# Layer 1 mixed attention: the feature softmax as POOL shift, one ScalarE exponential per 640 columns, VectorE sums

## The edit

POOL adds the negated maxima (broadcast over the 128 features) to `qk` into `e`, 640 columns of one token tile at a time, one such operation ahead of its rotary work and one between the two halves of it. ACT then takes one exponential of 640 columns in place instead of five of 128 with a bias and an accumulated sum. DVE sums all ten blocks of a group in one reduction before it inverts them. `tops` now waits for POOL's additions instead of ACT's exponentials.

```diff
+                def shift(n, t):
+                    pool.wait_ge(top_ready, QT * n + t + 1)
+                    if t == 0:
+                        after(pool, decayed, n)
+                    nc.gpsimd.tensor_tensor(e[:, t, :, :], qk[:, t, :, :],
+                                            top[:, t * HB:(t + 1) * HB].unsqueeze(2).broadcast_to([P, HB, EH]),
+                                            ALU.add).then_inc(shifted, 1)
+
                 for n in range(NG):
+                    shift(n, 0)
                     pool.wait_ge(q_read, QT * (n + 1))
...                  (the two halves of rsin = qk * sin)
+                    shift(n, 1)
                     after(pool, tt_done, NTT * (n - 1) + 3 if n else 0)
...                  (src = qk * cos, then src = src + rsin, which counts up rotated)
                 def softmax_exps(n, t):
-                    act.wait_ge(top_ready, QT * n + t + 1)
-                    if t == 0:
-                        after(act, decayed, n)
-                        after(act, inv_ready, n)
-                    for h in range(HB):
-                        at = t * HB + h
-                        last = nc.scalar.activation(e[:, t, h, :], qk[:, t, h, :], ACT.Exp, bias=top[:, at:at + 1],
-                                                    accum_out=total[:, at:at + 1])
-                    last.then_inc(e_ready, 1)
+                    act.wait_ge(shifted, QT * n + t + 1)
+                    nc.scalar.activation(e[:, t, :, :], e[:, t, :, :], ACT.Exp).then_inc(e_ready, 1)
...
                 def tops(n, t):
                     dve.wait_ge(q_read, QT * n + t + 1)
-                    after(dve, e_ready, QT * n)
+                    after(dve, shifted, QT * n)
...
                 def sums(n):
                     dve.wait_ge(e_ready, QT * (n + 1))
+                    nc.vector.tensor_reduce(total[:, :], e[:, :, :, :].rearrange("p t h e -> p (t h) e"), AX_X,
+                                            ALU.add).then_inc(total_ready, 1)
+                    dve.wait_ge(total_ready, n + 1)
                     nc.vector.reciprocal(inv[n % 2][:, :], total[:, :]).then_inc(inv_ready, 1)
```

More of the change, by code:

```diff
@@ L1881, in attention_mixed @@
         top_ready = sp.sem("top_ready")
+        shifted = sp.sem("shifted")
         e_ready = sp.sem("e_ready")
+        total_ready = sp.sem("total_ready")
         inv_ready = sp.sem("inv_ready")
```

## What the kernel has to compute

```python
HID, H, KV, D = (256, 16, 4, 128)          # 8 sequences of 256 tokens
q = hidden_states @ Wq;  k = hidden_states @ Wk;  v = hidden_states @ Wv
g = k
...
qs = jax.nn.softmax(q.astype(jnp.float32), axis=-1)
ks = jax.nn.softmax(k.astype(jnp.float32), axis=-1)
gl = jax.nn.log_sigmoid(g.astype(jnp.float32)) / GATE_NORM
sq = _apply_rotary(sq, cos, sin)
sk = _apply_rotary(sk, cos, sin)
# recurrence: S = S * exp(g_t) + k_t v_t ; o_t = q_t S     -> o_gla
scores = jnp.einsum('bqhd,bkhd->bhqk', sq, sk) * scale     # causal softmax -> y
o = 0.5 * y + 0.5 * o_gla
return o @ Wo
```

## The kernel as it stood

| | before |
|---|---|
| time, median of 3 runs | 2673.11 us (2671.01 to 2676.66) |
| the profiled execution: time, span | 2677.59 us, 2675.5 us |
| busy, whole span: PE, DVE, ACT, POOL | 77%, 52%, 47%, 36% |
| 1000 to 1100 us (inside this attention), busy of 100 us: PE, DVE, ACT, POOL | 93.03, 77.22, 74.97, 44.31 |
| granted TensorE clock in that stretch | 1.00 |

### One profiled run, no edit

The page is one execution under the profiler, slowest core; times in us unless marked ns, Lnnn a source line. Parts: engine busy times, 40 slices in busy tenths (PEclk is TensorE's granted clock), DMA queues, the critical chain, the costliest instruction groups (busy, mean ns, idle before and its releaser), DMA issues. The chain is left out here.

```text
span 2675.5 us, 39073 instructions
## 1 busy us (share of the span) xinstructions
PE 2068.0 (77%) x10912; PEld 1728.7 (65%) x10912; DVE 1387.1 (52%) x4489; ACT 1269.9 (47%) x4000; POOL 970.7 (36%) x1061
## 2 busy tenths in 40 slices
PE   3479989988379999999998984467994126989787
PEld 3268877766268777887787773456883124778665
DVE  3445543335458777787783235554334464556134
ACT  1156654431366777777773121463772103667121
POOL 0357750017253434443330001540005405778045
PEclk7689999988589999999999995788997557999788
DMA  5353323334200000000001110610553203331544
GB/s 230 123 211 116 120 75 107 106 102 128 94 1 1 1 1 1 1 1 1 1 1 35 42 34 2 272 63 26 160 158 106 64 0 122 97 101 50 183 146 136
DMA packets 135699, 215.34 MB, mean 80 GB/s; under 512 B 24954, under 2 KB 105151, under 8 KB 133840
## 3 DMA queue, kind: packets, MB, share of 16 engines
q1 hardware_dynamic: 117072, 168.95, 19.1%
q0 software_dynamic: 18432, 44.05, 5.2%
HBM read 137.44 MB, written 81.79 MB: 82 GB/s over the span
## 5 line engine op out<-in xcount | busy, mean ns | idle before, releaser
L1381 POOL TENSOR_TENSOR a_s<-a_s,a_rinv 128x128 f32<-128x128 f32 (+1 forms) x512 | 243.6, 504 | 133.9 <-DVE a_rinv L1543 130.9
L1488 ACT ACTIVATE a_s<-a_s,a_nmax 128x128 f32<-128x128 f32 (+1 forms) x512 | 227.0, 446 | 102.3 <-DVE a_nmax L1536 101.8
L961 POOL DMA_INDIRECT f_yg<-y,l_slot x128 | 126.7, 990 | 354.8 <-issue 339.1
L1536 DVE CUSTOM_DVE_ANT_0 a_s<-a_ring,all_cmask 128x128 f32<-128x128 f32 (+1 forms) x512 | 161.7, 354 | 151.9 <-PE a_ring L1421 149.6
L709 DVE TENSOR_TENSOR e_hid<-e_gate,e_pG 128x128 f32<-128x128 f32 (+1 forms) x192 | 59.3, 309 | 231.8 <-ACT e_gate L684 231.8
L2228 DVE SCALAR_TENSOR_TENSOR a_s<-a_s,a_rinv,a_g 128x128 f32<-128x128 f32 (+1 forms) x256 | 168.6, 700 | 4.6
L1439 PE MATMUL a_pv<-a_pT,a_v 128*128 128x256 f32 x512 | 161.4, 398 | 2.4 <-DVE a_pT L1547 2.4
L598 POOL DMA_INDIRECT e_yg<-y,l_slot x64 | 61.7, 964 | 261.9 <-SPq L572 242.1
L1930 POOL TENSOR_TENSOR a_rsin<-a_qk,a1w_sin 128x640 f32<-128x640 f32 x32 | 49.8, 1555 | 267.3 <-ACT a_qk L2106 267.3
L2209 DVE CUSTOM_DVE_ANT_0 a_s<-a_pS,all_cmask 128x128 f32<-128x128 f32 (+1 forms) x256 | 81.0, 353 | 122.6 <-PE a_pS L2010 122.5
L1427 PE MATMUL a_ppT<-all_ident,a_s 128*128 128x128 f32 x768 | 134.4, 286 | 11.2 <-POOL a_s L1381 11.2
(11 more groups left out here) (344 smaller groups left out, 6195.2 us busy)
## 6 DMA issues: line engine op xcount, KB each, us to landing
e_xs<-xg SPq DMA_DIRECT2D x176, 128.0 KB, 2.2
y<-e_ys SPq DMA_DIRECT2D x176, 128.0 KB, 1.7
l_wres<-in_L_resident SPq DMA_DIRECT2D x3, 4224.0 KB, 27.2
xg<-blank_zeros SPq DMA_DIRECT2D x4, 3072.0 KB, 20.1
a_qst<-qk_rows SPq DMA_DIRECT2D x192, 64.0 KB
a_kst<-qk_rows SPq DMA_DIRECT2D x192, 64.0 KB
s_w<-in_L_bank SPq DMA_DIRECT2D x32, 384.0 KB, 3.9
l0e_wres<-in_L_resident SPq DMA_DIRECT2D x4, 2432.0 KB, 18.8
```

Of the source, the lines that this page charges most:

```text
L961: nc.gpsimd.indirect_dma_start(out=yg[i % GR][:, :], out_offset=None, in_=y, in_offset=bass.IndirectOffsetOnAxis(ap=slot[:, t, j:j + 1], a ...
L1381: last = nc.gpsimd.tensor_tensor(rows, rows, rinv[:, H % RING, t:t + 1].broadcast_to([P, hi_ - lo_]), ALU.mult)
L1488: last = nc.scalar.activation(s[:, j, lo_:hi_], s[:, j, lo_:hi_], ACT.Exp, scale=-1.0, bias=nmax[:, j, t:t + 1], accum_out=rsum[:, j, t:t ...
L1536: last = nc.vector.tensor_tensor_reduce(s[:, j, lo_:hi_], ring[H % 2][:, lo_:hi_], const["cmask"][:, lo_:hi_], op0=ALU.add, scale=-scale, ...
```

## On the chip

New time over old: 1.0205, so slower.

The changed kernel takes 2726.24 us (median of 4 runs, 2725.14 to 2732.84) against 2674.89 us (median of 4). That is about 51 us slower. The two medians alone give a ratio of 1.0192; the ratio on record for the fast runs is 1.0205, with a 95% interval of 1.018 to 1.023. The profiled execution took 2725.93 us with a span of 2724.2 us.

A forecast was written before the change was run, and what follows sets the result against it. The prediction took PE to bound the attention, 93 of 100 us busy; 19 us gained on waits for ACT's copies against 32 us of added PE waits gave 13 us slower, 2686 us, range 2648 to 2730 us.

The forecast's parts named there:

- PE bounds this attention: In the attention, PE was taken as the limit: 93 of 100 us busy at full clock, about 18.5 us a group.
- ACT's exponentials would shrink to 0.73 us each: On ACT, two exponentials of 640 columns at about 0.73 us replace ten of 0.392 us, gaining some 2.4 us a group.
- this would take 19 us off PE's waits for ACT's copies: Where decay and softmax exponentials meet, 16 waits totalling 23.4 us would each lose 1.2 us: 19 us gained.
- PE's waits ahead of the scores would stay: PE's 25.2 us of waits there are the latency of turn, copy, scores, with ACT already free, and stay.
- Joins held by POOL: A DVE join with SBUF operands stood still until POOL's addition ended, taking 3.44 us instead of 0.75.
- Which joins are held: POOL would now work through most of DVE's joins, also that of phase 4; no separate size given.
- The route to PE: Late joins delay maxima, these POOL's shifts, then `rotated` holds ACT's next copy to `qk`; 32 us of PE waits.
- the slack there: Up to where PE must wait, some 3.4 us a group, about used up by later POOL end and reduction, 1.6 us each.
- The size, 1 us of PE time a group: PE would wait 1 us more in each of 32 groups, 32 us in all, set against the 19 us gained.

## Review

### Why the direction was right and the size too small

The main cause of the outcome: POOL's two new operations of 1.26 us a group, with their waits for DVE's maxima, push POOL's two rotary operations of 2.9 us onto one of DVE's joins (the operation that scales a head's exponentials and adds the linear attention's part to them; both of its tensors lie in SBUF), and in the traces a join that met them did not finish until they had. The joins take 92.4 us more (179.2 to 271.6 us), the output addition behind them is late, and PE waits for it 29.8 us instead of 0.7, in 15 of the 32 groups. With the join exchanged for an operation with one SBUF input, and all else of the change in place, the kernel took 2661.8 us instead of 2726.2.

- **PE bounds this attention: right.** PE was busy 93 of 100 us. The kernel before with a lighter join took 2671.5 us, as without it: DVE had room there.
- **ACT's exponentials would shrink to 0.73 us each: right,** 733 ns for 640 columns. **That this would take 19 us off PE's waits for ACT's copies was too much.** The 16 waits fell from 23.4 to 14.5 us, by 8.9. The prediction subtracted ACT's saving of 1.2 us from each of them. In the traces they come in pairs; one wait of a pair stayed at 1.68 us and only the other fell, from 1.47 to 0.20 us. With nothing left of the change but the larger exponentials (and a reduction over 2 of 128 features) the kernel took 2661.9 us against 2671.6: 10 us gained.
- **PE's waits ahead of the scores would stay: right,** 25.2 us before and 24.9 after.
- **Joins held by POOL: the right mechanism.** It was read from one row of the profile before, a join pair of 3.44 us instead of 0.75 that ended with a POOL operation. POOL's additions alone, put into the kernel before with nobody taking data from them, made it 2722.5 us instead of 2671.6.
- **Which joins are held was partly wrong.** The prediction had POOL work through most joins, with the one ahead of DVE's sums (phase 4) among them. In the traced groups at 1023 to 1060 us two of the four joins were held, the one ahead of the second maxima and the one ahead of the output addition (2.77 and 5.56 us for a pair), and the one ahead of the sums took 0.75 us.
- **The route to PE was wrong.** It was to go through late maxima, late shifts and a late `rotated`, until ACT's copy to `qk` kept PE from projecting. `rotated` did come late: ACT's wait for it rose from 15.3 to 67.0 us. But PE's wait for that copy only went from 6.3 to 7.4 us; the slack there held. The route that counted was DVE's program order: join, then the output addition, then PE's first output of the next group. The forecast rested its 32 us of PE waits on a route that gave 1.1 us, so that the direction came out right is in part luck: the cause was seen, the path to PE was not.
- **The size, 1 us of PE time a group, was half of what it costs.** Against the 2661.9 us without them, POOL's additions and the reduction cost 64.3 us, or 2.0 us in each of 32 groups. The additions alone cost 39.6 and the reduction alone 16.5; the remaining 8 are not clear of noise. PE's waits for DVE rose by 40.3 us, or 1.3 a group. The rest is not waiting for DVE: after one of the long waits the granted clock went to 0.50 for about 3 us, its mean in the steady stretch fell from 1.00 to 0.98, an estimated 12 us, and some 12 us are not accounted for. The prediction counted waits only. Both misses went the same way, 9 us too much gained and 32 us too little lost. So 13 us slower was forecast and 51 measured; the time lay inside the range, near its upper end.

The Trainium skill, "SBUF — State Buffer", section "Who interferes with whom", says that a DVE instruction with two SBUF inputs contends with a GpSimd instruction that reads SBUF. The section "Summary: rules for kernel authors" of that page of the Trainium skill says that the second of the two to issue is fully blocked until the first finishes. The trace agrees: a join that started at 1029.22, inside a POOL operation that ended at 1031.50, took 5.56 us for its pair, up to 1034.78, beyond the end of POOL's next operation at 1034.50. By "Who interferes with whom" in the Trainium skill's "SBUF — State Buffer", `tensor_reduce` never contends on trn2; here it took 286 and 409 ns in place of the join, with POOL's work unchanged.

### What to carry to other kernels

Before moving work from one engine to POOL, look at which DVE operations have both inputs in SBUF and when they run: POOL's busy share of 44% said nothing, since what counted was that two back-to-back operations of 2.9 us slid over one join. Look at its new waits too, as they move the work behind them just as its own time does. Price the idle engine's new work by what it displaces in time, not by its own 80 us, and follow what stands behind the held operation in the same engine's program. Putting the added operations alone into the old kernel, with nobody taking their results, is a cheap way to see such a cost by itself.

### What the runs showed of the hardware that was not expected

- Two DVE operations in a row (the two halves of a join) can each be held by one of two POOL operations in a row: the first of the pair was held until POOL's first ended, and POOL's second then started before DVE's second could finish, so a pair of 0.75 us took 5.56 us. DVE did not get through in the gap of about 0.08 us between POOL's two operations.
- The addition of a broadcast column took POOL 1255 ns for 640 columns, where the multiplication by the rotary table takes about 1550 ns for as many; the prediction had taken 1.55 us for the addition too.
- A wait of PE of 1.96 us left the granted clock at 1.00 one time, and one of the same length was followed by about 3 us at 0.50 another time. What decides between the two was not tried.
